# A graph-attention and attention layer pair on one core: 32-row bias passes, new orders and banks

**Trace summary.** One profiled execution on the slowest core, in us unless ns is written; L12 is line 12 of the kernel. 1 busy time (PEld: TensorE's weight loads), 2 busy tenths in 40 slices (PEclk: granted clock), 3 DMA queues, 4 the chain that ended last, 5 costly groups with the idle time before them and its releaser, 6 DMA issues.

```text
span 1868.9 us, 55654 instructions
## 1 busy us (share of the span) xinstructions
PE 1783.5 (95%) x22153; PEld 1300.9 (70%) x22153; DVE 1762.9 (94%) x3892; ACT 1758.8 (94%) x4244; POOL 1187.4 (64%) x1594
## 2 busy tenths in 40 slices
PE   2599999999999999999999999999999999999996
PEld 1367777777777777777777777777777777777764
DVE  6899999999999999999999999999999999999984
ACT  3799999999999999999999999999999999999982
POOL 6666666666666666666666666666666666666642
PEclk9899999999999999999999999999999999999998
DMA  4567667677677677776776766766767677667651
GB/s 129 93 118 130 133 127 140 122 130 139 125 130 137 129 131 129 133 134 129 131 133 126 135 132 128 140 124 128 137 128 132 134 131 134 124 130 139 116 116 43
DMA packets 754179, 237.38 MB, mean 127 GB/s; under 512 B 717824, under 2 KB 753152, under 8 KB 753920
## 3 DMA queue, kind: packets, MB, share of 16 engines
q1 hardware_dynamic: 753920, 233.83, 66.5%
HBM read 31.61 MB, written 25.17 MB: 30 GB/s over the span
## 4 chain that ended last, share of the span: by engine, by line
PE 79%; DMA 8%; DVE 8%; ACT 2%; POOL 2%; issue 1%; SPq 1%; POOLq 0%; DVEq 0%
PE ps L738 12%; PE ps L739 11%; PE ps L741 11%; PE ps L752 5%; DMA p0Ta<-p0n 4%; PE ps L766 4%; PE ps L772 4%; PE ps L811 3%; PE ps L817 3%; PE ps L814 3%; PE ps L730 3%; PE ps L731 3%; PE ps L732 3%; PE ps L792 3%; PE ps L789 3%; PE ps L786 3%
## 5 line engine op out<-in xcount | busy, mean ns | idle before, releaser
L367 POOL TENSOR_TENSOR eh<-fexp,hq 128x384 f32<-128x384 f32 x128 | 128.1, 1001 | 352.1 <-DVE fexp L598 352.1
L407 ACT ACTIVATE lk<-lk,mx 128x128 f32<-128x128 f32 x1024 | 313.9, 390 | 0.1
L738 PE MATMUL ps<-whi,h0T 128*128 128x384 f16 x768 | 253.1, 330 | 14.4 <-DMA h0T<-h0n 9.2
L739 PE MATMUL ps<-wlo,h0T 128*128 128x384 f16 x768 | 252.7, 329 | 0.0
L440 ACT ACTIVATE p<-ps,mx 128x128 f32<-128x128 f32 x768 | 208.8, 367 | 9.9 <-DVE mx L586 9.9
L371 POOL TENSOR_TENSOR h0n<-h,h0n 128x384 f16<-128x384 f32 x128 | 118.2, 923 | 112.1 <-ACT h0n L458 112.1
L378 POOL TENSOR_TENSOR hp<-hp 128x384 f16<-128x384 f32 x128 | 114.2, 893 | 91.8 <-ACT hp L469 91.7
L741 PE MATMUL ps<-whi,h0T 128*128 128x384 f16 x768 | 168.9, 329 | 0.0
L479 ACT ACTIVATE lk<-lk,mx 128x128 f32<-128x128 f32 x512 | 163.9, 405 | 4.2 <-DVE mx L638 4.2
L594 DVE TENSOR_TENSOR p0n<-lk,p0n 128x1024 f16<-128x1024 f32 x128 | 156.0, 1219 | 0.2 <-ACT p0n L430 0.2
L646 DVE TENSOR_REDUCE mx<-lk 128x8 f32<-128x1024 f32 x128 | 154.2, 1205 | 0.1
(11 more groups left out here) (188 smaller groups left out, 6935.6 us busy)
## 6 DMA issues: line engine op xcount, KB each, us to landing
xin<-in_x SPq DMA_DIRECT2D x128, 192.0 KB, 2.7
out_x<-res SPq DMA_DIRECT2D x128, 192.0 KB, 2.9
adj<-in_adj SPq DMA_DIRECT2D x16, 128.0 KB, 2.7
h0T<-h0n SPq DMA_TRANSPOSE x128, 2.8
rows_d<-sdT SPq DMA_DIRECT2D x128, 6.0 KB
p0Tb<-p0m SPq DMA_TRANSPOSE x128, 3.1
p0Ta<-p0n SPq DMA_TRANSPOSE x128, 4.4
h1T<-h1n SPq DMA_TRANSPOSE x128, 2.8
```

The lines of the kernel that those rows point to most:

```text
L407: last = nc.scalar.activation(lk[:, g % 3, h, :], lk[:, g % 3, h, :], ACT.Exp, bias=mx0[:, g % 2, h:h + 1])
L738: mm(dst, xT[:, 0, c, :], whi[:, w, c, :], start=(c == 0 and bias is None), stop=False)
L739: mm(dst, xT[:, 0, c, :], wlo[:, w, c, :], start=False, stop=False)
```

**Starting point.**

| | before |
|---|---|
| median of 3 runs | 1870.3 us (1867.23 to 1872.84) |
| profiled execution, its own time | 1870.86 us |
| its span in the profile | 1868.9 us |
| TensorE (PE) busy | 1783.5 us, 95% |
| VectorE (DVE) busy | 1762.9 us, 94% |
| ScalarE (ACT) busy | 1758.8 us, 94% |
| GpSimd (POOL) busy | 1187.4 us, 64% |
| chain of waits, by engine | PE 79%, DMA 8%, DVE 8%, ACT 2%, POOL 2% |

**Computes.**

```python
h = relu(layernorm(x))
# layer 0: 12 heads of 32
hh = h @ W                                   # H projection, a heads
t = tanh(hh)
z = t @ w_src + (t @ w_dst).T                # rank-1 sums per head, 128x128
z = where(adj, leaky_relu(z, 0.2), -999)
feat = elu(softmax(z) @ hh + b)
gate = sigmoid(h @ H_w.T + H_b)              # gate projection, bias H_b
x = x + gate * feat + (1 - gate) * h
# layer 1: 6 heads of 64
h = relu(layernorm(x))
q, k, v = h @ Wq + bq, h @ Wk + bk, h @ Wv + bv
p = softmax(q @ k.T / 8 + where(adj, 0, -9e15))
x = x + (p @ v) @ Wf + bf                    # output projection, bias bf
```

**Change tried.**

- The bias operands grow from 96 to 128 rows, and the three parts of each bias now lie on rows 96, 97 and 98; the bias passes read rows 96 to 127 only. `three_parts` is rewritten for this, with selector columns `rows_3` and a column of `ident`, and runs one step earlier.
- Each bias pass stands apart from its projection. The gate's is issued behind the rank passes, the output's behind the last values of layer 0 (`pv0_mm`) and ahead of the V projection; the projections then add to the opened bank (`start=False`).
- Eleven stages get other PSUM banks.
- The bodies of all engines are in another order with other lags. `ths` moves from VectorE to GpSimd, `cx_lo` and `mask` from GpSimd to VectorE. ScalarE keeps its stages.
- TensorE's first body waits for `wlo_done` at 2 x KC and `bias_split` at 1, where before only its third (KC) and fourth bodies did.

The diff, cut to its core:

```diff
-        B_G, B_HH, B_SD, B_ZZ, B_PV0, B_QK = 3, 4, 0, 5, 1, 2
-        B_V, B_S, B_P1T, B_PV1, B_O = 4, 5, 0, 0, 2
+        B_G, B_HH, B_SD, B_ZZ, B_PV0, B_QK = 4, 2, 3, 5, 3, 0
+        B_V, B_S, B_P1T, B_PV1, B_O = 2, 0, 2, 3, 7
...
             def three_parts(row, parts, a, b, done):
+                rest, some = split_rest, part
                 step(nc.gpsimd.tensor_scalar(row, row, a, b, ALU.mult, ALU.mult))
-                step(nc.gpsimd.tensor_copy(parts[:], row[0:96]))
-                step(nc.gpsimd.tensor_tensor(rest, row[0:96], parts[:], ALU.subtract))
-                step(nc.gpsimd.tensor_copy(part[64:96], rest[64:96]))
-                step(nc.gpsimd.tensor_copy(parts[32:64], rest[32:64]))
-                nc.gpsimd.tensor_tensor(parts[64:96], rest[64:96], part[64:96], ALU.subtract).then_inc(bias_split, 1)
+                step(nc.gpsimd.tensor_scalar(row, row, rows_3[:, 0:1], 1.0, ALU.mult, ALU.mult))
+                for after_row in (rows_3[:, 1:2], ident[:, 98:99]):
+                    step(nc.gpsimd.tensor_copy(some, row))
+                    step(nc.gpsimd.tensor_scalar(rest, some, after_row, 1.0, ALU.mult, ALU.mult))
+                    step(nc.gpsimd.tensor_tensor(row, row, rest, ALU.subtract))
+                nc.gpsimd.tensor_copy(parts[:], row).then_inc(bias_split, 1)
                 pool.wait_ge(bias_split, done)
...
# GpSimd, g = t - 2 (on VectorE before, g = t - 3)
+                    after(pool, "th", g)
+                    nc.gpsimd.tensor_tensor(ths[:, g % 2], th[:, g % 2, :].unsqueeze(1).to_broadcast([P, 2, D]), w_ds[:],
+                                        ALU.mult).then_inc(s["ths"], 1)
...
# VectorE, g = t - 8 and g = t - 3 (on GpSimd before, g = t - 8 and g = t - 2)
+                    nc.vector.tensor_tensor(cxn[:, g % 2, 1], cx[:, g % 2, :], cxn[:, g % 2, 0], ALU.subtract).then_inc(s["cx_lo"], 1)
...
+                    nc.vector.tensor_scalar(maskb[:, g % 6, :], adj8[:, g % 24, :], -1.0, -NEG, ALU.add, ALU.mult).then_inc(s["mask"], 1)
...
-            def project(dst, xT, w, bias=None, stop=True):
+            def project(dst, xT, w, bias=None, start=True, stop=True):
...
-                    mm(dst, xT[:, 0, c, :], whi[:, w, c, :], start=(c == 0 and bias is None), stop=False)
+                    mm(dst, xT[:, 0, c, :], whi[:, w, c, :], start=(c == 0 and bias is None and start), stop=False)
```

Its new lines around the bias passes:

```diff
+                    last.then_inc(s["z_mm"], 1)
+                if t < NB:
+                    g = t
+                    after(pe, "tg", g - 1)
+                    mm(ps[:, B_G, 0:D], sel_b[96:128, :], hb3[96:128, :], start=True, stop=False).then_inc(s["gate_bias_mm"], 1)
...
+                    last.then_inc(s["pv0_mm"], 1)
+                if 0 <= t - 6 < NB:
+                    g = t - 6
+                    after(pe, "lkb", g + 4)
+                    mm(ps[:, B_O, 0:D], sel_b[96:128, :], fb3[96:128, :], start=True, stop=False).then_inc(s["out_bias_mm"], 1)
+                if 0 <= t - 5 < NB:
+                    g = t - 5
+                    after(pe, "hp32", g + 5)
+                    project(ps[:, B_V, 0:D], h1T[:, g % 2], W_V).then_inc(s["v_mm"], 1)
+                if 0 <= t - 1 < NB:
+                    g = t - 1
                     after(pe, "sd_lo", g)
+                    after(pe, "feat", g - 2)
                     nc.tensor.transpose(sdT_bank, sdn[:, g % 2, :], identh[:]).then_inc(s["sdT_mm"], 1)
```

More of the change, by code:

```diff
@@ L70, in program @@
         b0r = sb("b0r", [P, E])
[L71 to L75, removed]
+        sel_b = sb("sel_b", [P, P], BF16)
+        rows_3 = sb("rows_3", [P, 2])
+        hb3 = sb("hb3", [P, D], BF16)
+        fb3 = sb("fb3", [P, D], BF16)
         mcol = sb("mcol", [P, 2, KC])
@@ L196, in program @@
         names = """
[L197 to L201, removed]
+            bn0 aggr0 ve0 rstd0 nmr0 h0 hq xh h0_hi h0_lo H_mm th hp32 hp_hi hp_lo gate_bias_mm gate_mm tg
+            ths sd32 sd_hi sd_lo sdT_mm sdT mask z_mm lka lkb mx0a mx0b mx0s mx0sb p0a p0b p0Ta_hi p0Ta_lo
+            pv0a_mm p0Tb_hi p0Tb_lo pv0_mm rd0 feat fexp elu eh gated x1 bn1 aggr1 ve1 rstd1 nmr1 h1 h1_hi
+            h1_lo q_mm qk_mm v_mm qk sc_mm mx1 p1 p1T_mm v_hi v_lo p1_hi p1_lo pv1_mm rd1 cx cx_hi cx_lo
+            out_bias_mm out_mm res""".split()
         s = {n: sem(n) for n in names}
@@ L291, in _ @@
             nc.gpsimd.memset(tops[:, W_Q:W_Q + 1], W_TOP * SCALE).then_inc(consts_set, 1)
[L292 to L297, removed]
+            nc.gpsimd.memset(sel_b[:], 1.0).then_inc(consts_set, 1)
             for m in (identb, identh, rows_d, sdn):
@@ L349, in body @@
+                if 0 <= t - 2 < NB:
+                    g = t - 2
+                    after(pool, "th", g)
+                    nc.gpsimd.tensor_tensor(ths[:, g % 2], th[:, g % 2, :].unsqueeze(1).to_broadcast([P, 2, D]), w_ds[:],
+                                        ALU.mult).then_inc(s["ths"], 1)
+                    after(pool, "hq", g)
+                    nc.gpsimd.tensor_tensor(xh[:, g % 4, :], xin[:, g % 6, :], hq[:, g % 4, :], ALU.add).then_inc(s["xh"], 1)
                 if 0 <= t - 5 < NB:
@@ L400, in body @@
             def body(t):
+                if 0 <= t - 4 < NB:
+                    g = t - 4
+                    after(act, "mx0sb", g)
+                    for h in range(2 * AB, A):
+                        last = nc.scalar.activation(lk[:, g % 3, h, :], lk[:, g % 3, h, :], ACT.Exp, bias=mx0[:, g % 2, h:h + 1])
+                    last.then_inc(s["p0b"], 1)
+                if 0 <= t - 2 < NB:
+                    g = t - 2
+                    after(act, "hp32", g)
+                    nc.scalar.copy(hp[:, g % 3, 0, :, 0:E], hp32[:, g % 2]).then_inc(s["hp_hi"], 1)
+                    after(act, "gate_mm", g)
+                    nc.scalar.activation(gb[:, g % 4, :], ps[:, B_G, 0:D], ACT.Tanh, scale=fac[:, W_G:W_G + 1]).then_inc(s["tg"], 1)
@@ new lines, in body @@
+                if 0 <= t - 7 < NB:
+                    g = t - 7
+                    after(act, "p1T_mm", g)
+                    nc.scalar.mul(p1T[:, g % 2, 0], two_banks(B_P1T, KC), PS).then_inc(s["p1_hi"], 1)
+                if 0 <= t - 4 < NB:
+                    g = t - 4
+                    after(act, "p0b", g)
+                    nc.scalar.copy(p0m[:, g % 2, 0], lk[:, g % 3, 2 * AB:A, :]).then_inc(s["p0Tb_hi"], 1)
+                if t < NB:
+                    g = t
+                    after(act, "nmr0", g)
+                    nc.scalar.activation(h0[:, g % 3, :], xin[:, g % 6, :], ACT.Relu, bias=nmr[0][:, g % 2, :],
+                                         scale=rstd[0][:, g % 2, :]).then_inc(s["h0"], 1)
+                    after(act, "h0", g)
+                    nc.scalar.copy(h0n[:, g % 2, 0], h0[:, g % 3, :]).then_inc(s["h0_hi"], 1)
@@ L401, in body @@
                 if 0 <= t - 3 < NB:
                     g = t - 3
[L403 to L408, removed]
+                    after(act, "z_mm", g)
@@ L422, in body @@
                     nc.scalar.copy(h1n[:, g % 2, 0], h1[:, g % 2, :]).then_inc(s["h1_hi"], 1)
-                if 0 <= t - 2 < NB:
-                    g = t - 2
-                    after(act, "sdT_mm", g)
-                    nc.scalar.copy(sdT[:, g % 2, :], sdT_bank).then_inc(s["sdT"], 1)
                 if 0 <= t - 3 < NB:
                     g = t - 3
-                    after(act, "p0a", g)
-                    nc.scalar.copy(p0n[:, g % 2, 0], lk[:, g % 3, 0:2 * AB, :]).then_inc(s["p0Ta_hi"], 1)
-                if 0 <= t - 4 < NB:
-                    g = t - 4
-                    after(act, "feat", g)
-                    nc.scalar.activation(fexp[:, g % 2, :], feat[:, g % 2, :], ACT.Exp, bias=neg1[:]).then_inc(s["fexp"], 1)
+                    after(act, "mx0s", g)
+                    for h in range(0, 2 * AB):
+                        last = nc.scalar.activation(lk[:, g % 3, h, :], lk[:, g % 3, h, :], ACT.Exp, bias=mx0[:, g % 2, h:h + 1])
+                    last.then_inc(s["p0a"], 1)
                 if 0 <= t - 6 < NB:
@@ L474, in body @@
                                   fac[:, W_V:W_V + 1]).then_inc(s["v_hi"], 1)
-                if 0 <= t - 2 < NB:
-                    g = t - 2
-                    after(act, "mx0sb", g)
-                    for h in range(2 * AB, A):
-                        last = nc.scalar.activation(lk[:, g % 3, h, :], lk[:, g % 3, h, :], ACT.Exp, bias=mx0[:, g % 2, h:h + 1])
-                    last.then_inc(s["p0b"], 1)
+                if 0 <= t - 3 < NB:
+                    g = t - 3
+                    after(act, "p0a", g)
+                    nc.scalar.copy(p0n[:, g % 2, 0], lk[:, g % 3, 0:2 * AB, :]).then_inc(s["p0Ta_hi"], 1)
             for t in range(STEPS):
@@ L586, in body @@
                     nc.vector.tensor_reduce(mx1[:, g % 2], two_banks(B_S, KC), AX_X, ALU.max, negate=True).then_inc(s["mx1"], 1)
+                if t < NB:
+                    g = t
+                    loaded(dve, x_loaded, g, 6)
```

(115 more changed lines are left out.)

321 lines of the change are left out of this document (102 added, 219 removed).

**Estimate beforehand.** The prediction took TensorE to set the pace, with ScalarE capping any gain at about 20 us. Its sum was 1870 - 22 + 23 + 5 = 1876 us, expected between 1850 and 1900.

**After the run.** Run time went up by 3.1%.

| | before | after |
|---|---|---|
| median | 1869.82 us (1867.23 to 1872.84, 4 runs) | 1929.07 us (1927.65 to 1932.47, 4 runs) |
| ratio to before, 95% interval | | 1.0313 (1.0301 to 1.0325) |
| span of the profiled execution | 1868.9 us | 1927.3 us |
| TensorE busy | 1783.5 us, 95% | 1800.3 us, 93% |
| VectorE busy | 1762.9 us, 94% | 1832.7 us, 95% |

A forecast was written before the change was run, and what follows sets the result against it.

The forecast's parts named there:

- slower (0.43): Whole kernel: a chance of 0.43 that the change makes it slower by over 0.3%.
- two terms of TensorE that cancel: TensorE's bias passes: 22 us saved on the gate's pass, 23 us lost on the output's pass.
- a guess of 5 us: Added for TensorE's first projection waiting for the gate's grown bias split, and for more tightly chained PSUM banks.
- the way to the other side: Faster case: the lone output bias pass pays no gaps and the new order stalls nowhere; the kernel ends near 1853 us.
- VectorE is off the path: VectorE loses the ths product, 0.96 us a step, and gets smaller work, which was said not to affect the time.
- the wait of sdn's turn for feat: PSUM banks: VectorE must finish feat within about two passes of work before sdn's turn may start; part of 5 us.
- 22 us off for the gate's bias pass beside the rank passes: TensorE: the pass leaves its own 0.17 us slot and runs free beside three 32-row passes, 0.17 x 128 = 22 us.
- 23 us back for the lone output pass with a gap on each side: TensorE: a 32-row pass between full-height passes adds two height changes of about 0.09 us, 0.18 x 128 = 23 us.

**Why the prediction was wrong.**

The prediction was 1876 us, between 1850 and 1900; 1929.07 us was measured. That it leaned to slower (0.43) was luck: its 6 us of loss were two terms of TensorE that cancel and a guess of 5 us, and none of them is what made the kernel slow. Its figure for the way to the other side, 1853 us with no gaps and no stalls, still held the 5 us for banks and start; without them it is 1848 us.

Some names: x1 is the sum of `eh` and `xh` on VectorE, the result of layer 0 for a graph; hp, p0n and p0m are operands of layer 0's value passes, whose low halves are subtractions on GpSimd (hp, p0m) and VectorE (p0n); p0Ta is p0n as the DMA queue transposes it; p1T goes into the value passes of layer 1 (pv1); res is the output of a graph.

**The step that failed: VectorE is off the path.** The prediction said that VectorE loses the ths product of 0.96 us a step, gets smaller work, and so does not matter. It took every instruction's duration over from the kernel before. But x1, with both inputs in SBUF, went from 0.55 to 1.24 us in each steady step, because the new order puts GpSimd's subtraction for the low half of hp beside it. VectorE's busy time rose by 70 us in all. The trace shows hp beside x1 in every steady step and x1 at 0.55 us as soon as there is no hp beside it. With one wait added to the changed kernel, which lets hp begin only behind x1, x1 took 0.55 us in all 128 steps and the kernel fell from 1929 to 1906 us. In the kernel before, GpSimd's xh moved ahead of hp and nothing else, a small cast on VectorE was held by xh: that cost 0.82 us of VectorE's time a step and took the kernel from 1871.69 to 1932.84 us, as much as the whole change. The Trainium skill, GPSIMD Engine Reference, section "Specifications", says that GpSimd's SBUF interfaces are shared with VectorE and that there is contention with VectorE instructions that have two SBUF inputs or run in a mode with two ports; the trace agrees, with 1.24 us for 0.55.

**How the hold became time.** It sits in a ring of waits that the new order had closed: output projection, then res, eh, p0n, x1, p1T on VectorE, then pv1 and all that follows on TensorE up to the next output projection, 14.13 us round. A step of before took 13.83 us. TensorE waits for p1T in every step of the changed kernel, 39.2 us in all for 1.9 before; with hp kept off x1 that is 4.3 us. Without the 0.69 us of hold the ring would be about 13.4 us (an estimate, 14.13 less 0.69), shorter than a step of before.

**The term for banks and start, 5 us, was far too small.** The start alone was 7 us, counted to the first x1. TensorE's first projection begins at 39.48 us, for 30.61 us before, because TensorE waits for the split of the gate's bias on GpSimd, which runs from 27.3 to 34.9 us in nine instructions; what the new lags add to the start is not separated from it. The steps cost 31.5 us even with the hold gone, 14.08 us for 13.83. The prediction named only the wait of sdn's turn for feat, and that is small in the changed kernel (3.7 us in all). What binds in its place, once the hold is gone, is TensorE's wait for the p0Ta transfer: 37.6 us for 12.7 before, 25 of the 31.5 us. This transfer lands after 5.4 us where it took 4.4 before, is fed by a p0n that now comes behind res and eh, and stands in the queue behind the store of res and the load of x. Which of these makes the wait stays open. With p0n moved up ahead of res the kernel took 1964.66 us, 58 us more, since the store and with it the transfer then waited for res. With the transfers moved ahead of the store and the load it took 1935.19 us, 29 us more; the wait for p0Ta fell to 15.0 us, but the load of x came too late and the turn of sdn then waited for feat. Both edits made a wait of their own.

**The terms of TensorE were right as occupancy and wrong as time.** The prediction took 22 us off for the gate's bias pass beside the rank passes and put 23 us back for the lone output pass with a gap on each side. The trace shows the first starting 0.01 us behind the rank passes, and this group of four taking 0.32 us to the next full-height pass, as the three did before. It shows the second taking 0.38 us from start to start, where 0.35 was expected. On the lone pass of another height the Trainium skill, TensorEngine Tiling (Array Packing), section "Key Properties", says that a change of tiling mode drains TensorE; the trace agrees, with about 0.1 us on each side. But TensorE was no longer the bound. In the changed kernel with hp moved behind p0m on GpSimd (1926.9 us), making the output pass full height freed 24 us of TensorE's time and gave 5.5 us; taking the gate's pass from beside the rank passes as well then cost 8.7 us and not 22.

**The main cause of the measured outcome** is the new order of the engines. Of 59 us, 23 are what keeping GpSimd's hp off x1 gives back (measured, less whatever the added wait may cost), and 7 are the later start (read from the trace). The rest, some 29 us, comes in the steps and is explained only in part: with the hold gone TensorE waits 25 us longer for the p0Ta transfer than before (read from the trace; what makes it wait is not shown). That the bias passes are not the cause is read from TensorE's rows and from the small effect of the two edits to them. No run has the new bias passes in the old order.

**What to carry to other kernels.**

When an order is changed, count on the durations of before only for instructions whose neighbours on the other engines stay: for each VectorE instruction with two SBUF inputs, look which GpSimd instruction will run beside it, and give GpSimd its slots beside reductions and PSUM readers, which kept their durations here. A kernel in which three engines are busy for 94% or more is likely to have many rings of nearly equal length; follow the chain of waits once round, and ask of each edit, an experiment's too, which ring it lengthens before asking what it removes. A saved slot on the busiest engine is worth its full length only as long as that engine sets the pace.

**What the runs showed of the hardware.**

- GpSimd held VectorE not only in sums of two SBUF tensors: in the kernel before with xh moved up, a cast of 128x24 elements with one SBUF input took 1.01 us instead of 0.19 beside GpSimd's xh. It happened once between 240 and 1740 us in the kernel before as it was: at 1546.4 us the same cast, with GpSimd's hp beside it, took 0.91 us, and 0.19 in the other steps. GpSimd is held in turn (xh 1.44 for 1.00 us, hp 1.09 for 0.89). The time held is shown as busy time of the instruction and not as idle time before it, so the lists of waits do not have it; what shows it is a longer mean of an unchanged instruction.
- The hold did not touch instructions with an input in PSUM or reductions over many elements. Beside GpSimd's subtraction for p0m, p1T took 0.94 us (0.95 in the kernel before) and, in the changed kernel with hp waiting for x1, qkT 0.98 us (1.02 before).
- Four 32-row passes, three of 512 columns in float16 and one of 384 columns in bfloat16, start within 0.01 us of one another, and the next full-height pass follows after 0.32 us, as behind three.
- The issue of the p0Ta transfer took 1.9 us where another transpose was issued just ahead of it, and 2.8 us behind a store and a load of 192 KB each.
